# A state-space layer on eight cores: a running sum moved behind two scans, and one slab's v made by GpSimd and ScalarE

## The chip, the cores and the metric

The kernel runs on the 8 cores of one Trainium2 chip. Each core computes 2,048 rows of the output, and the cores don't talk to each other. The time is the device time of the slowest core, in microseconds. The profile is of the slowest core of one execution, core 2.

## What is computed

The input x has 16,384 rows (time steps) of 1,024 columns. It is normalised row by row, and three things are added up:

```python
xn = layernorm(x)
delta = softplus(xn @ Wd.T + bd)
a_pos = softplus(a_log) + 0.0001                 # 1024 x 16
# for each time step, each column d and each of 16 states n
state = exp(-delta * a_pos) * state + delta * b_param * xn
y = state.sum(-1)
attn = y @ Wo.T + bo
ffn = sqrt((xn @ cos(theta + theta_noise))**2 + (xn @ sin(phi + phi_noise))**2)
out = x + attn + ffn
```

The recurrence over time is the long part: 1,024 columns times 16 states, each a chain over all time steps.

## The kernel before

**Tiling.** A core holds its rows transposed: 128 columns of the model on the partitions, time along the free axis. Its 2,048 time steps are two passes of 1,024 (T), and the 1,024 columns are 8 slabs of 128. So there are 16 slabs (s = 0 to 15; 8 to 15 are the second pass). Slabs 0 and 15 are cut in two halves of 512 steps, which makes 18 units u. In each unit 16 scans run, one for each state n. Scan Q = 16 u + n is one instruction on VectorE (`scan_state`, L553). It reads abar = exp(-delta * a_pos), made by ScalarE (`abar_exp`, L696) up to four scans ahead, and v = delta * xn, which is the same for all 16 scans of a unit. It writes a ring of six tiles (grot). TensorE multiplies each with a diagonal matrix of b_param and sums over n in PSUM (L964).

**Where v lies.** v is a PSUM tile (vps) of 1,024 columns. For most slabs (the tuple `BY_POOL`, slabs 2 to 7 and 9 to 15) GpSimd makes it, in place of xn in SBUF (`v_product`, L1121), in step n = 11 of the unit before. The scan n = 0 of such a slab reads that SBUF tile. ScalarE copies it to vps once the last scan of the unit before is done (`v_copy`, L703), and scans 1 to 15 read vps. For the others, slabs 0, 1 and 8, VectorE makes v straight into vps between two scans (`vmult`, L504).

**The lead-in.** A core needs the state at its first time step. It computes it from the 128 steps ahead of its own rows: for slab 0 with four short scans (L514), for slabs 1 to 7 from sums. ScalarE makes the seven lead-in deltas (L650, L653) in obuf. GpSimd multiplies them with xn (`lead_v`, L1079). VectorE then runs one running sum along time over all seven (L606, 903 columns, restarted by a mask for each slab). Per slab s GpSimd then multiplies that with the decay rates (`lead_a`, L1094), ScalarE takes the exponential of 2,048 columns (`lead_exp`, L666), GpSimd multiplies and folds (`lead_mul` L1100, `lead_fold` L1105, `lead_fold2` L1110), and VectorE sums the rest to win, the first state (`sum_lead`, L523). Scan n = 0 of slab s waits for win.

**The order of the work** is written out by hand. Every engine walks through Q = 16 to 287, and tables say what stands behind or ahead of which scan: `LEAD_A`, `LEAD_E`, `LEAD_V`, `LEAD_F`, `LEAD_G` and `LEAD_S` for the lead-in steps of slabs 1 to 7, `NOISE_AT` for GpSimd's additions of theta and its noise (L1136). After odd scans of the first pass GpSimd copies the last column of two grot tiles to gcar (`keep_pair`, L1129). These are the carries to the second half or pass. Scan Q may overwrite tile Q mod 6 only when the copy that covers scan Q - 6 is done. So the copies stand in GpSimd's queue among its long instructions, and scans wait for them.

```python
if q >= GR:
    e.wait_ge(ymm, q - GR + 1)
    if carries((q - GR) // 16):
        e.wait_ge(gsave, saved_by(q - GR))
```

The places of the change are two. The first is the start of unit 1 (Q = 16), where VectorE waits for `lead_v` and runs L606. The second is the step from unit 1 to unit 2 (Q = 31 to 33), where slab 1 begins.

Of the kernel before, what the change touches and what calls it, by code (L numbers as in the profile page):

```python
# [29 lines left out]
def unit_of(s):  # L30

    return 0 if s == 0 else s + 1


def vs_of(s):

    return s + 2

BY_POOL = tuple(range(2, 8)) + tuple(range(9, 16))


def vs_dve(s):

    return vs_of(s) - len([k for k in BY_POOL if k <= s])

# [25 lines left out]
LEAD_V = {23: 1, 39: 2, 52: 3, 65: 4, 77: 5, 92: 6, 105: 7}  # L73
LEAD_F = {25: 1, 41: 2, 54: 3, 67: 4, 80: 5, 94: 6, 107: 7}
LEAD_G = {26: 1, 42: 2, 55: 3, 68: 4, 81: 5, 95: 6, 108: 7}
LEAD_S = {30: 1, 45: 2, 58: 3, 71: 4, 84: 5, 98: 6, 111: 7}


KEPT = 6
# [58 lines left out]
def _build():  # L138
# [20 lines left out]
    with es:  # L159
# [200 lines left out]
        def wait_v(e, s):  # L360

            if s in BY_POOL:
                e.wait_ge(vpl, BY_POOL.index(s) + 1)
                e.wait_ge(vcp, BY_POOL.index(s) + 1)
                e.wait_ge(scan, 16 * unit_of(s) + 1)
# [113 lines left out]
        def _(e):  # L479
# [15 lines left out]
            def vmult(s, c0, c1, done, before):  # L495
                par = (s % 2) * T
                e.wait_ge(spL, done)
                if before:
                    e.wait_ge(scan, before)
                if s == 8:  # L500
                    e.wait_ge(xw, 8)
                elif s == 0:
                    e.wait_ge(xev_a, 5 if c0 == 0 else NS0)
                e.tensor_tensor(out=vps[:, c0:c1], in0=delta[:, par + c0:par + c1],  # L504
                                in1=xn_slab(s, c0, c1), op=ALU.mult).then_inc(vmul, 1)
# [15 lines left out]
            def sum_lead(s):  # L521
                e.wait_ge(wf2, s)
                e.tensor_reduce(out=win[:, s * NST:(s + 1) * NST], in_=aw3[:, :, 0:32],  # L523
                                op=ALU.add, axis=mybir.AxisListType.X).then_inc(wred, 1)

            def scan_state(u, n):
                p, s, c0, c1 = UNITS[u]
                q = 16 * u + n
                ab, g, dt = (q % 4) * T, (q % GR) * T, s % 8
                e.wait_ge(aexp, q + 1)  # L530
                if n == 0:
                    if s in BY_POOL and u != 17:
                        e.wait_ge(vpl, BY_POOL.index(s) + 1)
                    elif s not in BY_POOL:
                        e.wait_ge(vmul, {0: 1, 1: 2}.get(u, vs_dve(s)))
                    if p == 0 and u != 1:
                        e.wait_ge(wred, s + 1)
# [4 lines that stand above are left out]
                if u in (1, 17):  # L542
                    e.wait_ge(gsave, saved_by(q - 16))
                if p == 0 and u != 1:
                    first = win[:, s * NST + n:s * NST + n + 1]
                else:
                    first = gcar[:, dt * NST + n:dt * NST + n + 1]
                v = vps[:, c0:c1]
                if s in BY_POOL and n == 0 and u != 17:
                    v = xn_slab(s, c0, c1)  # L550
                elif s in BY_POOL and n == 1:
                    e.wait_ge(vcp, BY_POOL.index(s) + 1)
                e.tensor_tensor_scan(out=grot[:, g + c0:g + c1], data0=abar[:, ab + c0:ab + c1],  # L553
                                     data1=v, initial=first,
                                     op0=ALU.mult, op1=ALU.add).then_inc(scan, 1)
# [44 lines left out]
            for u in range(1, NU):  # L600
                p, s, c0, c1 = UNITS[u]
                for n in range(NST):
                    if u == 1 and n == 0:
                        e.wait_ge(vwm, 1)
                        e.wait_ge(mk_set, 2)
                        e.tensor_tensor_scan(out=dtw2, data0=msk, data1=dtw2, initial=0.0,  # L606
                                             op0=ALU.mult, op1=ALU.add).then_inc(csum, 1)
                    scan_state(u, n)
                    if 16 * u + n in LEAD_S:
                        sum_lead(LEAD_S[16 * u + n])  # L610
                    if 16 * u + n == STAT_END + 1:
                        e.wait_ge(rs_set, 1)
                        e.tensor_tensor(out=nr8[:], in0=nm8[:], in1=rs8[:], op=ALU.mult).then_inc(nr_set, 1)
                if 1 <= u <= 15 and s + 1 not in BY_POOL:
                    vmult(s + 1, 0, T, vs_of(s + 1), 16 * (u + 1))
# [698 lines left out]
```

## Time and profile before

| | us |
|---|---|
| median of 3 runs | 648.14 (647.95 to 650.25) |
| the profiled execution | 647.61 |
| its span on the slowest core | 646.1 |
| spans of the eight cores | 643.0 to 646.1 |
| busy: VectorE / ScalarE / TensorE / GpSimd | 617.6 / 517.7 / 426.5 / 374.7 |

The span runs from the first to the last instruction on the core; the execution's time is 1.5 us longer. The names of engines in the rows are PE (TensorE), DVE (VectorE), ACT (ScalarE), POOL (GpSimd) and SP (SyncE). In the timelines each row has the start in us from the span's start, how long it lasts, the engine, the line, the operation, the tile it writes and those that it reads, the shapes, and how many instructions the row merges. In brackets stands how long the engine had been idle, and who ended that. An instruction's row reaches a little, some 0.07 us, into the next one's.

### The profile page before, as it was taken

How to read it: one execution, taken by the hardware profiler on the slowest of the kernel's cores; microseconds unless marked ns; L12 is line 12 of the kernel's file. 1: busy time of each engine (PE TensorE's matmuls, PEld its weight loads, DVE VectorE, ACT ScalarE, POOL GpSimd, SP SyncE). 2: the span in 40 equal slices, each digit the busy share in tenths (PEclk: the TensorE clock that was granted, in tenths of full speed). 3: DMA queues.
4: the chain of work that ended last, by engine and by line, in shares of the span. 5: the costliest groups of instructions: out<-in, count | busy, mean ns of one | idle time of the engine just before them, and what ended most of it. 6: DMA issues, size and time to landing. Idle time of an engine off the chain costs nothing.

```text
span 646.1 us, 7691 instructions; the slowest of 8 cores (643.0 to 646.1 us)
## 1 busy us (share of the span) xinstructions
PE 426.5 (66%) x1750; PEld 174.5 (27%) x1784; DVE 617.6 (96%) x355; ACT 517.7 (80%) x600; POOL 374.7 (58%) x326
## 2 busy tenths in 40 slices
PE   2474554633667676654896869797797879776762
PEld 1362110100112121232432323242342424232220
DVE  4988999999999999999999999999999999999993
ACT  2966889889999999787687897987786977986870
POOL 2856969699756797887256654533242554741320
PEclk9877775565759778988899998999898989999977
DMA  8899046644292216295324431553536351336997
GB/s 231 216 230 276 1 110 180 165 131 155 74 220 74 82 65 190 62 210 126 83 77 119 143 101 62 112 89 66 98 67 97 65 115 49 85 70 91 153 193 208
DMA packets 36300, 79.81 MB, mean 124 GB/s; under 512 B 11424, under 2 KB 11680, under 8 KB 36256
## 3 DMA queue, kind: packets, MB, share of 16 engines
q1 hardware_dynamic: 28480, 56.11, 27.8%
q0 software_dynamic: 7488, 23.07, 23.4%
q8 instruction: 16, 0.26, 0.2%
q14 instruction: 28, 0.23, 0.1%
q10 hardware_dynamic: 288, 0.14, 0.1%
HBM read 68.82 MB, written 23.07 MB: 142 GB/s over the span
## 4 chain that ended last, share of the span: by engine, by line
DVE 33%; ACT 26%; issue 24%; PE 11%; POOL 2%; DVEq 1%; DMA 1%; ACTq 0%; POOLq 0%
DVE grot L553 31%; ACT abar L696 15%; PE yp L964 3%; PE F L938 2%; ACT sq L731 2%; PE F L947 1%; PE F L923 1%; PE F L892 1%; ACT cos_bf L722 1%; ACT y_st L717 1%; DMA sq<-xin 1%; PE F L880 1%; ACT sq L736 1%; ACT delta L683 1%; ACT yhi L661 1%
## 5 line engine op out<-in xcount | busy, mean ns | idle before, releaser
L696 ACT ACTIVATE abar<-delta,nega 128x1024 f32<-128x1024 f32 (+1 forms) x288 | 292.9, 1044 | 56.6 <-DVE grot L553 54.9
L553 DVE TENSOR_TENSOR_SCAN grot<-abar,gcar,vps 128x1024 bf16<-128x1024 f32 (+1 forms) x153 | 293.3, 1994 | 1.0 <-ACT abar L696 1.0
L964 PE MATMUL yp<-grot,dgr 128*128 128x512 bf16 x496 | 177.8, 432 | 165.4 <-DVE grot L553 138.8
L553 DVE TENSOR_TENSOR_SCAN grot<-abar,win,vps 128x1024 bf16<-128x1024 f32 (+1 forms) x122 | 257.7, 2178 | 2.4 <-ACT vps L703 1.3
L964 PEld LDWEIGHTS yp<-grot,dgr 128*128 128x128 bf16 x512 | 43.7, 101 | 275.1 <-issue 254.0
L1149 POOL TENSOR_TENSOR sq<-sq 128x512 f32<-128x512 f32 x32 | 44.9, 1402 | 63.0 <-ACT sq L731 62.9
L892 PE MATMUL F<-xnbf,wd_bf 128*128 128x512 bf16 x238 | 69.2, 416 | 5.2 <-ACT sq L731 3.7
L1129 POOL COPY gcar<-grot 128x2 bf16<-128x2 bf16 x80 | 24.0, 300 | 82.3 <-DVE grot L553 82.2
L1154 POOL TENSOR_TENSOR xh<-xh,sq 128x512 f32<-128x512 f32 x32 | 42.0, 1312 | 48.0 <-ACT sq L738 47.4
L923 PE MATMUL F<-cos_bf,xnbf 128*128 128x512 bf16 x171 | 52.8, 436 | 7.9 <-ACT sq L731 5.1
L923 PE MATMUL F<-sin_bf,xnbf 128*128 128x512 bf16 x175 | 44.9, 379 | 0.1
L1143 POOL TENSOR_TENSOR xh<-xh,bot 128x512 f32<-128x512 f32 x32 | 41.9, 1308 | 0.1
L892 PEld LDWEIGHTS F<-xnbf,wd_bf 128*128 128x128 bf16 x240 | 25.1, 106 | 41.0 <-issue 18.9
L938 PE MATMUL F<-wo_st,y_st 128*128 128x512 bf16 x122 | 32.3, 391 | 5.4 <-ACT sq L731 5.2
L1100 POOL TENSOR_TENSOR yhi<-yhi,xn 128x2048 f32<-128x2048 f32 x7 | 31.7, 4526 | 2.7 <-ACT yhi L666 2.6
L731 ACT ACTIVATE sq<-F 128x1024 f32<-128x1024 f32 x32 | 32.1, 1004 | 0.0
L1121 POOL TENSOR_TENSOR xn<-delta,xn 128x1024 f32<-128x1024 f32 x13 | 31.2, 2401 | 0.0
L677 ACT ACTIVATE delta<-F,csts 128x1024 f32<-128x1024 f32 x15 | 16.6, 1105 | 17.4 <-PE F L892 17.4
L923 PEld LDWEIGHTS F<-cos_bf,xnbf 128*128 128x128 bf16 x176 | 18.8, 109 | 36.3 <-issue 22.2
L1094 POOL TENSOR_TENSOR yhi<-obuf,nega 128x2048 f32<-128x2048 f32 x7 | 25.3, 3621 | 5.3 <-DVE win L523 2.8
L923 PE MATMUL F<-cos_bf,xn 128*128 128x512 bf16 x78 | 20.8, 387 | 4.0 <-ACT sq L731 3.7
L923 PEld LDWEIGHTS F<-sin_bf,xnbf 128*128 128x128 bf16 x176 | 17.1, 97 | 21.0 <-issue 0.4
(131 smaller groups left out, 579.2 us busy)
## 6 DMA issues: line engine op xcount, KB each, us to landing
dgr<-dgm POOLq DMA_DIRECT2D x16, 512.0 KB, 6.8
xh<-xin SPq DMA_DIRECT2D x32, 256.0 KB, 4.2
out<-xh SPq DMA_DIRECT2D x32, 256.0 KB, 2.6
out<-obuf POOLq DMA_DIRECT2D x16, 512.0 KB, 7.0
wo_st<-xin SPq DMA_DIRECT2D x8, 512.0 KB, 11.0
y_st<-xin SPq DMA_DIRECT2D x6, 512.0 KB, 6.4
obuf<-xin SPq DMA_DIRECT2D x5, 512.0 KB, 11.4
xn<-xkeep SPq DMA_DIRECT2D x10, 256.0 KB, 2.9
```

What stands on the lines that cost most here:

```text
L553: e.tensor_tensor_scan(out=grot[:, g + c0:g + c1], data0=abar[:, ab + c0:ab + c1], data1=v, initial=first, op0=ALU.mult, op1=ALU.add).then ...
L696: e.activation(out=abar[:, ab + c0:ab + c1], in_=delta[:, par + c0:par + c1], func=AF.Exp, scale=nega[:, dt * NST + n:dt * NST + n + 1]).t ...
L731: e.activation(out=sq_t[j % 2], in_=job_buf(("F", j))[:], func=AF.Square).then_inc(sqr, 1)
L892: t = e.matmul(b[:, o:o + 512], wd_bf[:, (s % 8) * 1024 + k * P:(s % 8) * 1024 + (k + 1) * P], xnbf[:, k * T + c0:k * T + c0 + 512], start ...
L923: t = e.matmul(b[:, part * 512:(part + 1) * 512], x, (cos_bf, sin_bf)[part][:, k * 1024 + h * 512:k * 1024 + (h + 1) * 512], start=(k == 0 ...
L938: t = e.matmul(b[:, h * 512:(h + 1) * 512], y_slab(k)[:, i * P:(i + 1) * P], wo_bf[:, k * 1024 + h * 512:k * 1024 + (h + 1) * 512], start= ...
L964: t = e.matmul(yp[:, a:a + 512], dgr[:, (s % 2) * 2048 + n * P:(s % 2) * 2048 + (n + 1) * P], grot[:, g + a:g + a + 512], start=(n == 0), ...
L1100: e.tensor_tensor(out=aw3, in0=aw3, in1=xnw[:, s * P:(s + 1) * P].unsqueeze(1).broadcast_to([P, NST, P]), op=ALU.mult).then_inc(wml, 1)
L1121: e.tensor_tensor(out=x, in0=delta[:, (s % 2) * T:(s % 2 + 1) * T], in1=x, op=ALU.mult).then_inc(vpl, 1)
L1143: e.tensor_tensor(out=xh_of(j), in0=xh_of(j), in1=bot[:, h * 512:(h + 1) * 512], op=ALU.add).then_inc(xbo, 1)
L1149: e.tensor_tensor(out=s2[:, 0:512], in0=s2[:, 0:512], in1=s2[:, 512:1024], op=ALU.add).then_inc(ssum, 1)
L1154: e.tensor_tensor(out=xh_of(j), in0=xh_of(j), in1=sq_t[j % 2][:, 0:512], op=ALU.add).then_inc(macc, 1)
```

## The change

L606 is issued behind scans 16 and 17 and not ahead of scan 16. Slab 1 joins `BY_POOL`. GpSimd makes its v (L1121) at Q = 27, ScalarE copies it (L703) ahead of the abar of scan 35, and VectorE's L504 for slab 1 goes. Scan 32 then reads v from SBUF, and scan 33 waits for the copy. VectorE sums slab 1's lead-in (L523) behind scan 31, and not behind scan 30.

```diff
-BY_POOL = tuple(range(2, 8)) + tuple(range(9, 16))
+BY_POOL = tuple(range(1, 8)) + tuple(range(9, 16))
...
-LEAD_S = {30: 1, 45: 2, 58: 3, 71: 4, 84: 5, 98: 6, 111: 7}
+LEAD_S = {31: 1, 45: 2, 58: 3, 71: 4, 84: 5, 98: 6, 111: 7}
...
                 for n in range(NST):
-                    if u == 1 and n == 0:
+                    if u == 1 and n == 2:
                         e.wait_ge(vwm, 1)
                         e.wait_ge(mk_set, 2)
                         e.tensor_tensor_scan(out=dtw2, data0=msk, data1=dtw2, initial=0.0,
```

On VectorE, from the last scans of unit 0 to the first of slab 1 (the scans and L606 are named SCALAR_TENSOR_TENSOR here; gcar, win are the first states; - is before, + is after):

```order
 L504 TENSOR_TENSOR vps<-delta,xn 128x512
+L553 SCALAR_TENSOR_TENSOR grot<-abar,gcar,vps 128x512 x2
 L606 SCALAR_TENSOR_TENSOR obuf<-yhi,obuf 128x903
-L553 SCALAR_TENSOR_TENSOR grot<-abar,gcar,vps 128x512 x15
+L553 SCALAR_TENSOR_TENSOR grot<-abar,gcar,vps 128x512 x14
 L523 TENSOR_REDUCE win<-yhi 128x16
-L553 SCALAR_TENSOR_TENSOR grot<-abar,gcar,vps 128x512
-L504 TENSOR_TENSOR vps<-delta,xn 128x1024
-L553 SCALAR_TENSOR_TENSOR grot<-abar,win,vps 128x1024 x14
+L553 SCALAR_TENSOR_TENSOR grot<-abar,win,xn 128x1024
+L553 SCALAR_TENSOR_TENSOR grot<-abar,win,vps 128x1024 x13
```

L606 has two scans ahead of it. Slab 1's L504 is gone, and its first scan reads xn, where v now stands.

On GpSimd, at Q = 26 to 29, behind the second fold of slab 1's lead-in:

```order
 L1129 COPY gcar<-grot 128x2
 L1110 TENSOR_TENSOR yhi<-yhi 128x16x32
+L1121 TENSOR_TENSOR xn<-delta,xn 128x1024
 L1129 COPY gcar<-grot 128x2
 L1136 TENSOR_TENSOR sq<-sq 128x1024
```

The product stands ahead of the copy of the carries of scans 26 and 27, and the addition of noise comes right behind that copy, as before.

## Rows read from the trace of the kernel before

**Rows 1.** The page, busy time, share of the span and instructions.
```profile
PE 426.5 (66%) x1750; PEld 174.5 (27%) x1784; DVE 617.6 (96%) x355; ACT 517.7 (80%) x600; POOL 374.7 (58%) x326
```

**Rows 2.** Waits of VectorE: total us, times, longest us.
```profile
DVE bn L483 <- DMA sq<-xin: 5.9, 1, 5.9
...
DVE obuf L606 <- POOL xn L1079: 2.2, 1, 2.2
DVE sq L621 <- PE F L947: 2.1, 1, 2.1
DVE grot L553 <- ACT abar L696: 1.6, 3, 0.7
```

**Rows 3.** Timeline of VectorE from L606 to the scans of slab 1.
```profile
57.17 2.04 DVE L606 TENSOR_TENSOR_SCAN obuf<-yhi,obuf 128x903 f32<-128x903 f32 x1 [2.20 <-POOL xn L1079]
59.13 17.65 DVE L553 TENSOR_TENSOR_SCAN grot<-abar,gcar,vps 128x512 bf16<-128x512 f32 x15
76.70 0.66 DVE L523 TENSOR_REDUCE win<-yhi 128x16 f32<-128x512 f32 x1
77.28 1.27 DVE L553 TENSOR_TENSOR_SCAN grot<-abar,gcar,vps 128x512 bf16<-128x512 f32 x1
78.66 2.40 DVE L504 TENSOR_TENSOR vps<-delta,xn 128x1024 f32<-128x1024 f32 x1
81.37 31.44 DVE L553 TENSOR_TENSOR_SCAN grot<-abar,win,vps 128x1024 bf16<-128x1024 f32 x14 [0.31 <-POOL gcar L1129]
```

**Rows 4.** Timeline of ScalarE, three rows of unit 1.
```profile
54.85 2.54 ACT L696 ACTIVATE abar<-delta,nega 128x512 f32<-128x512 f32 x4
...
64.62 1.90 ACT L666 ACTIVATE yhi<-yhi 128x2048 f32<-128x2048 f32 x1
...
70.37 1.04 ACT L683 ACTIVATE delta<-delta 128x1024 f32<-128x1024 f32 x1
```

**Rows 5.** Timeline of GpSimd over units 1 and 2.
```profile
55.09 1.91 POOL L1079 TENSOR_TENSOR xn<-obuf,xn 128x896 f32<-128x896 f32 x1
59.48 3.61 POOL L1094 TENSOR_TENSOR yhi<-obuf,nega 128x2048 f32<-128x2048 f32 x1 [2.48 <-DVE obuf L606]
63.03 0.19 POOL L1129 COPY gcar<-grot 128x2 bf16<-128x2 bf16 x1
64.03 0.19 POOL L1129 COPY gcar<-grot 128x2 bf16<-128x2 bf16 x1 [0.81 <-DVE grot L553]
...
73.64 0.18 POOL L1129 COPY gcar<-grot 128x2 bf16<-128x2 bf16 x1
...
75.04 0.18 POOL L1129 COPY gcar<-grot 128x2 bf16<-128x2 bf16 x1
75.18 2.35 POOL L1136 TENSOR_TENSOR sq<-sq 128x1024 f32<-128x1024 f32 x1
...
79.92 1.18 POOL L1129 COPY gcar<-grot 128x2 bf16<-128x2 bf16 x1
...
95.04 0.18 POOL L1129 COPY gcar<-grot 128x2 bf16<-128x2 bf16 x1 [1.94 <-DVE grot L553]
```

**Rows 6.** Timelines of GpSimd and ScalarE: product and copy of slab 2's v.
```profile
107.67 2.35 POOL L1121 TENSOR_TENSOR xn<-delta,xn 128x1024 f32<-128x1024 f32 x1
109.96 0.19 POOL L1129 COPY gcar<-grot 128x2 bf16<-128x2 bf16 x1
...
117.98 1.03 ACT L703 ACTIVATE vps<-xn 128x1024 f32<-128x1024 f32 x1 [1.09 <-DVE grot L553]
```

**Rows 7.** Timelines of GpSimd and VectorE at first scans of slabs 2 and 4.
```profile
114.85 3.62 POOL L1094 TENSOR_TENSOR yhi<-obuf,nega 128x2048 f32<-128x2048 f32 x1
117.80 2.81 DVE L553 TENSOR_TENSOR_SCAN grot<-abar,win,xn 128x1024 bf16<-128x1024 f32 x1
118.40 2.19 POOL L1129 COPY gcar<-grot 128x2 bf16<-128x2 bf16 x1
...
192.88 2.32 DVE L553 TENSOR_TENSOR_SCAN grot<-abar,win,xn 128x1024 bf16<-128x1024 f32 x1
```

## The prediction

> **What bounds the kernel now.** I read the page's busy line first: VectorE is busy 617.6 of 646.1 us, 96% [rows 1]. The next engine, ScalarE, stands at 80%. The reader should see that only about 28 us of VectorE are idle in all. The waits by engine come second: of VectorE's idle time 5.9 us lie in front of the first statistics, waiting for the first load, 2.2 us in front of L606, and 2.1 us in the tail [rows 2]. All waits for ScalarE's decay factors (abar) together are 1.6 us. So VectorE sets the end. Whatever VectorE is spared before the tail arrives at the end, unless a later wait takes it. The timeline of VectorE over the two places that change comes third [rows 3], and the timelines of ScalarE and GpSimd beside it [rows 4, 5].
>
> I number the scans 0 to 287: scans 16 to 31 are the second half of slab 0 (512 columns), and scan 32 is the first of slab 1 (1,024 columns). VectorE waits 2.20 us for GpSimd's lead-in product, runs the running sum at 57.17, and starts scan 16 only at 59.13. The abars of scans 16 to 19 had been made from 54.85 on [rows 4], so scan 16 was held by the order alone. At 78.66 VectorE makes slab 1's v in 2.40 us (L504), and scan 32 starts at 81.37.
>
> **Part 1, the running sum behind scans 16 and 17.** The first abar of the four is done at 54.85 + 2.54 / 4 = 55.49, say 55.57 with its last results written (an estimate, 0.08 us more). A hand-over between engines costs about 0.17 us: the product on GpSimd ends at 55.09 + 1.91 = 57.00 [rows 5], and L606 starts at 57.17. So scan 16 starts at 55.74. Fifteen scans take 76.70 - 59.13 = 17.57 us, 1.171 us each. Two of them end their slots at 58.08, when the product has been ready for 1.1 us. The sum occupies 59.13 - 57.17 = 1.96 us, so scan 18 starts at 60.04, where it now starts at 59.13 + 2.34 = 61.47. That is **1.43 us earlier**. The ends are 0, if scan 16 could not start before 57.17 after all, and 2.20 us, the whole wait.
>
> What is late next is GpSimd. The sum's result comes at 58.08 + 2.04 = 60.12, and lead_a (L1094) starts 0.27 us behind, at 60.39, which is 0.91 us later than now. Behind it on GpSimd's queue stand the copies of carries (L1129) that scans six places on wait for. The first is done by 60.39 + 3.55 + 0.19 = 64.13, and scan 22 needs it at 60.04 + 4.68 = 64.72, so it fits. Now GpSimd idles 0.81 us before the second copy, since scan 19 is not done [rows 5]. With scan 19 done at 62.5 this idle goes, and the queue ends up only 0.10 us later than now. The copy that now starts at 73.64 is done by about 73.9, and scan 30 wants it at 60.04 + 12 × 1.171 = 74.09. That is a margin of 0.2 us, thin, but the wait of the next part swallows any miss. ScalarE's lead_exp (L666, 1.90 us) must wait for lead_a until 64.1 and is done at 66.1, and GpSimd wants it at 66.8: no cost. The sum of slab 1's lead-in (L523), moved one scan back, is 0.6 us of VectorE before and after.
>
> **Part 2, slab 1's v on GpSimd and ScalarE.** Taken from VectorE: L504. Added to GpSimd: one product, which occupies 109.96 - 107.67 = 2.29 us where slab 2 has it now [rows 6]. Added to ScalarE: one copy of 1.03 us [rows 6], in a stretch in which ScalarE waits for the scans, so it costs nothing. No DMA is added or moved.
>
> The product stands behind the second fold (L1110) and in front of the carry copy that now starts at 75.04. Scan 32 waits for both. The product starts at 75.04 + 0.10 = 75.14. Its delta is there, since the logarithm of delta (L683) ends at 71.41 [rows 4]. The copy then runs at 77.43 to 77.61, and scan 32 may go at 77.78. VectorE is there earlier: scan 31 frees it at 60.04 + 14 × 1.171 = 76.43, and L523 takes 0.58 us, so it is ready at 77.01. It waits 0.77 us.
>
> Now the place on which my number hangs. Directly behind that copy GpSimd starts the addition of noise (L1136, 2.35 us), 0.14 us after the copy's start [rows 5], that is at 77.57, before scan 32 can go. Scan 32 reads abar and v, both in SBUF, where other scans read v in PSUM. The rows show what this does. At 117.80 such a scan lasted 2.81 us against 2.32 alone: GpSimd's lead_a had until 118.47 to run, and the scan ended 2.14 us after that, at 120.61. The copy that GpSimd put behind lead_a lasted 2.19 us instead of 0.18, until the scan was done [rows 7]. L504 itself at 78.66 shows the same, 2.40 us with GpSimd's addition in front, and a 1.18 us copy behind it. So each waits for the other's whole instruction. The Trainium skill, page "SBUF — State Buffer", section "Who interferes with whom", says this in general: a VectorE instruction with two inputs in SBUF and a GpSimd instruction that reads SBUF exclude each other for the whole length of whichever came first. By that rule the gain of the whole change is the 1.6 us worked out here, and by a plain reading of the diff 3.6 us; the trace agrees, with its 2.81 and 2.19 us.
>
> So scan 32 is held until 77.57 + 2.35 = 79.92, ends at 82.06, and scan 33 starts 0.07 us before that, at 81.99. Now scan 33 starts at 81.37 + (31.44 - 0.07) / 14 = 83.61, an instruction starting some 0.07 us before the row of the one ahead ends. **All in all 1.62 us**, of which part 1 is 1.43: from VectorE's slot after scan 31 to scan 33 it was 83.61 - 78.45 = 5.16 us and becomes 81.99 - 77.01 = 4.98. The product's removal thus brings nearly nothing, since the noise addition is moved into its way.
>
> Behind that, GpSimd has the blocked copy, one more addition, lead_a for slab 2 and two additions to run, some 2 us behind its present order against VectorE. At the end of that stretch, at 95.04, it now waits 1.94 us for a scan [rows 5]. So it is back in step by then, and I charge nothing. All later events are started by scans, so they move with them.
>
> **The sum.** The profiled execution took 647.61 us with a span of 646.1. Less 1.6 this is 646.0. The median of the runs is 0.5 us above that execution, so I forecast **646.5 us**. The bounds of its terms (a hand-over of 0.1 to 0.4 us, part 1 kept or lost at scan 32) give this case 645.7 to 647.5.
>
> **The rivals.**
> *The scan does not wait for the noise addition.* Then scan 32 starts at 77.78, scan 33 at 80.02, the gain is 3.59 us and the time 644.5. For it: 0.2 us decide which of the two is first, and the scan at 192.88 lasted 2.32 us, unhindered [rows 7]. Against: the addition has nothing to wait for, and starts before the copy that releases the scan is even drained. Chance 0.12.
>
> *The gain is lost again.* A later wait that is not started by a scan takes it (VectorE waits for ScalarE later, 1.6 us in all, or in the tail, 2.1 us [rows 2]), or the product comes later than I think, from 77.0 on, since its delta or lead_exp is late. Time 648.1. For it: thin margins at three copies. Against: VectorE runs hundreds of us without a pause, and delta has 3.7 us to spare. Chance 0.11.
>
> *Slower: GpSimd keeps its turn.* If, at the end of the noise addition, the scan that waits is not served, GpSimd has all of this ready to run: a copy, the next addition, a copy, and lead_a for slab 2. With the slots read above, 0.15 + 2.30 + 0.15 + 3.62, scan 32 is held until about 86.1 instead of 79.9, and scan 33 starts at 88.1 instead of 83.6: 4.5 us slower, 652.7. It decides by who is served at the first boundary. Against it speak the copy of 2.19 us at 118.40 and the one of 1.18 us at 79.92 [rows 5, 7], which stood behind and had to wait. Chance 0.03.
>
> *The change doesn't do what it says* can't be had here: the order of the instructions shows both moves.
>
> **How the numbers follow.** Forecast 0.72, the three rivals 0.12, 0.11 and 0.03, and 0.02 for the rest. The likeliest gives 646.5. The range runs from 644.3, just under the first rival, to 648.2, just over the second. A measurement of this kernel can tell about 0.5%, 3.2 us, from no change. Faster by more than that needs 644.9 or less: 0.12. Slower by more: 0.04. Within: 0.84.
>
> **What would show it.** In the profile after: scan 16 near 55.7 and L606 near 58.1 without a wait in front; scan 18 near 60.0; a scan of slab 1 that reads v from SBUF, held to near 82.1 by an L1136 that began before it; a copy L1129 of about 2.2 us beside it; scan 33 near 82.0. If that scan lasts about 2.3 us and GpSimd's addition stands behind it, the first rival holds. If GpSimd's lead_a for slab 2 runs before scan 32 ends, the third does. If scan 33 is early but the end is not, the second does, and the waits of VectorE show where.

## The result, and the profile after

The changed kernel takes 646.85 us (median of 9 runs, 646.38 to 647.41); the kernel before took 649.1 us beside it (9 runs, 647.95 to 650.25). The ratio is 0.9969, with a 95% interval of 0.9960 to 0.9978: 2.0 us less, between 1.4 and 2.6. Timed once more beside the experiments (e0_change_again) it was 647.34 against 648.93 us, ratio 0.9974 (0.9965 to 0.9983), 1.7 us less, between 1.1 and 2.3. Gains in us are worked out from the ratio here; the medians of the first pair alone differ by 2.25 us. The forecast was 1.6 us less and 646.5 us. Of the profiled executions only that of e5_v_and_noise had a lower granted clock on some cores (0.79 to 0.80 on cores 4 to 7, 0.85 to 0.86 on the others), so of it only cores 0 to 3 are read.

The busy line of the page after (the slowest core is core 6) answers to [rows 1]:

```profile
PE 434.9 (67%) x1784; PEld 177.6 (28%) x1784; DVE 617.3 (96%) x354; ACT 518.7 (80%) x601; POOL 377.7 (59%) x327
```

VectorE has one instruction less and only 0.3 us less to do. L504's 2.40 us are gone, but the first scan of slab 1 now lasts 4.27 us in place of 2.24. The waits of VectorE, in the columns of [rows 2]:

```profile
DVE bn L483 <- DMA sq<-xin: 6.1, 1, 6.1
...
DVE sq L621 <- PE F L947: 2.1, 1, 2.1
DVE grot L553 <- ACT abar L696: 1.8, 3, 1.0
DVE grot L553 <- ACT vps L703: 1.8, 2, 1.3
```

The 2.2 us in front of L606 no longer stand there. 1.0 us of it came back as the wait of scan 16 for its abar. The timeline of VectorE after, over the stretch of [rows 3]:

```profile
54.22 0.67 DVE L504 TENSOR_TENSOR vps<-delta,xn 128x512 f32<-128x512 f32 x1
55.84 2.45 DVE L553 TENSOR_TENSOR_SCAN grot<-abar,gcar,vps 128x512 bf16<-128x512 f32 x2 [0.96 <-ACT abar L696]
58.21 2.02 DVE L606 TENSOR_TENSOR_SCAN obuf<-yhi,obuf 128x903 f32<-128x903 f32 x1
60.14 16.48 DVE L553 TENSOR_TENSOR_SCAN grot<-abar,gcar,vps 128x512 bf16<-128x512 f32 x14
76.55 0.65 DVE L523 TENSOR_REDUCE win<-yhi 128x16 f32<-128x512 f32 x1
77.83 4.27 DVE L553 TENSOR_TENSOR_SCAN grot<-abar,win,xn 128x1024 bf16<-128x1024 f32 x1 [0.63 <-POOL gcar L1129]
82.02 17.98 DVE L553 TENSOR_TENSOR_SCAN grot<-abar,win,vps 128x1024 bf16<-128x1024 f32 x8
```

And that of GpSimd beside it, which answers to [rows 5]:

```profile
60.49 3.61 POOL L1094 TENSOR_TENSOR yhi<-obuf,nega 128x2048 f32<-128x2048 f32 x1 [3.58 <-DVE obuf L606]
...
75.16 2.36 POOL L1121 TENSOR_TENSOR xn<-delta,xn 128x1024 f32<-128x1024 f32 x1
77.45 0.20 POOL L1129 COPY gcar<-grot 128x2 bf16<-128x2 bf16 x1
77.59 2.36 POOL L1136 TENSOR_TENSOR sq<-sq 128x1024 f32<-128x1024 f32 x1
79.89 2.19 POOL L1129 COPY gcar<-grot 128x2 bf16<-128x2 bf16 x1
82.04 2.35 POOL L1136 TENSOR_TENSOR xh<-xh 128x1024 f32<-128x1024 f32 x1
84.34 0.18 POOL L1129 COPY gcar<-grot 128x2 bf16<-128x2 bf16 x1
84.48 3.62 POOL L1094 TENSOR_TENSOR yhi<-obuf,nega 128x2048 f32<-128x2048 f32 x1
```

The reader should lay these two side by side. The noise addition begins at 77.59, and the scan of slab 1, released by the copy ahead of it, at 77.83, 0.24 us too late. The scan's row is 4.27 us long, of which 2.1 us are its own and the rest is the addition's: it ends at 82.10, 2.15 us after the addition (79.95). The copy of 0.2 us behind the addition lasts 2.19 us, as it must wait in turn. Not every scan is held so: the eight that follow read v from PSUM and take (17.98 - 0.07) / 8 = 2.24 us each, though GpSimd runs another addition and lead_a beside them.

The cores reach this place at times that differ by 3 us, since their first loads do. So all places below are given from the start of the 512-column L504 on the same core (54.30 in the profile before). Read from the timelines of all eight cores:

| us from L504 | before | after | forecast |
|---|---|---|---|
| L606 | +2.85 to +2.88 | +3.99 to +4.01 | +3.78 |
| scan 18 | +7.17 | +5.92 | +5.74 |
| scan 32 starts | +27.03 to +27.09 | +23.61 to +23.95 | +23.48 |
| scan 33 starts | +29.30 to +29.35 | +27.78 to +27.82 | +27.69 |
| first scan of slab 2 | +63.45 to +63.51 | +61.95 to +61.98 | |
| tail (first L621), median | +578.9 | +577.5 | |

(scan 18 from the cores of the two pages alone.) The gain is 1.5 us at scan 33 and at slab 2, and 1.4 in the tail. In e0_change_again scan 33 starts at +27.77 to +27.82 on seven cores and at +27.65 on one.

### The profile page after: what moved, and what is told of

It is laid out like the page before. It is cut to its first block, busy times and chain, and to the rows that moved or that the text cites. A ratio compares the mean times of both kernels' runs of the same rounds, so it can differ in the third digit from the quotient of the medians.

```text
span 645.6 us, 7729 instructions; the slowest of 8 cores (641.3 to 645.6 us)
## 1 busy us (share of the span) xinstructions
PE 434.9 (67%) x1784; PEld 177.6 (28%) x1784; DVE 617.3 (96%) x354; ACT 518.7 (80%) x601; POOL 377.7 (59%) x327
## 4 chain that ended last, share of the span: by engine, by line
DVE 31%; ACT 26%; issue 22%; PE 15%; POOL 2%; DMA 1%; DVEq 1%; ACTq 0%; POOLq 0%
DVE grot L553 28%; ACT abar L696 14%; PE yp L964 4%; PE F L923 3%; PE F L938 2%; PE F L892 2%; ACT sq L731 2%; PE F L947 1%; PE F L880 1%; ACT cos_bf L722 1%; ACT y_st L717 1%; DMA sq<-xin 1%; ACT sq L736 1%; ACT delta L683 1%; ACT L722 1%
## 5 line engine op out<-in xcount | busy, mean ns | idle before, releaser
L964 PE MATMUL yp<-grot,dgr 128*128 128x512 bf16 x512 | 184.2, 436 | 160.8 <-DVE grot L553 134.3
L964 PEld LDWEIGHTS yp<-grot,dgr 128*128 128x128 bf16 x512 | 44.0, 101 | 273.3 <-issue 251.6
L892 PE MATMUL F<-xnbf,wd_bf 128*128 128x512 bf16 x240 | 70.7, 422 | 5.1 <-ACT sq L731 3.7
L892 PEld LDWEIGHTS F<-xnbf,wd_bf 128*128 128x128 bf16 x240 | 25.6, 108 | 42.4 <-issue 21.7
L938 PE MATMUL F<-wo_st,y_st 128*128 128x512 bf16 x128 | 33.1, 390 | 5.2 <-ACT sq L731 5.2
L1121 POOL TENSOR_TENSOR xn<-delta,xn 128x1024 f32<-128x1024 f32 x14 | 33.6, 2398 | 0.0
L738 ACT ACTIVATE sq<-sq 128x512 f32<-128x512 f32 x32 | 20.1, 630 | 2.9
```

The lines of the kernel that those rows point to most:

```text
L892: t = e.matmul(b[:, o:o + 512], wd_bf[:, (s % 8) * 1024 + k * P:(s % 8) * 1024 + (k + 1) * P], xnbf[:, k * T + c0:k * T + c0 + 512], start ...
L938: t = e.matmul(b[:, h * 512:(h + 1) * 512], y_slab(k)[:, i * P:(i + 1) * P], wo_bf[:, k * 1024 + h * 512:k * 1024 + (h + 1) * 512], start= ...
L964: t = e.matmul(yp[:, a:a + 512], dgr[:, (s % 2) * 2048 + n * P:(s % 2) * 2048 + (n + 1) * P], grot[:, g + a:g + a + 512], start=(n == 0), ...
L1121: e.tensor_tensor(out=x, in0=delta[:, (s % 2) * T:(s % 2 + 1) * T], in1=x, op=ALU.mult).then_inc(vpl, 1)
```

## The experiments

Each kernel differs from the changed one by the edit shown. Ratios are to the kernel before, timed on the same chip (median 649.07 us beside e1 to e4, 648.93 beside e5 to e8).

**e1_sum_only: part 1 alone.**

```diff
-BY_POOL = tuple(range(1, 8)) + tuple(range(9, 16))
+BY_POOL = tuple(range(2, 8)) + tuple(range(9, 16))
```

> Only part 1: the running sum behind scans 16 and 17; slab 1's v stays with VectorE (L504). Measured from the start of the 512-column L504, scan 33 starts at +29.28 us before and at +27.80 with the whole change. My theory (GpSimd's noise addition blocks whatever VectorE runs with two SBUF inputs there, and GpSimd's queue sets the time of scan 32): L504 is ready at +23.1, is held by the addition until +23.4, ends at +24.5, scan 33 at +27.1, so 2.2 us under the kernel before and 0.7 us under the whole change, ratio near 0.9966. Rival, the two parts just add up (1.3 for the sum, 0.2 for v): scan 33 at +28.0, ratio 0.998.

Measured: 647.77 us, ratio 0.9983 (0.9973 to 0.9994). Scan 33 starts at +26.9 to +27.3 on five cores, as I expected, and at +29.5 on the other three, 0, 2 and 4. The expected ratio, 0.9966, was missed. The slowest core counts, and cores 2 and 4, two of the late three, have the longest spans (646.7 and 646.8 us). The timelines of VectorE and GpSimd on core 0 show what happened there:

```profile
76.43 3.40 DVE L504 TENSOR_TENSOR vps<-delta,xn 128x1024 f32<-128x1024 f32 x1
...
73.96 2.35 POOL L1136 TENSOR_TENSOR sq<-sq 128x1024 f32<-128x1024 f32 x1
76.26 0.18 POOL L1129 COPY gcar<-grot 128x2 bf16<-128x2 bf16 x1
76.40 2.34 POOL L1136 TENSOR_TENSOR xh<-xh 128x1024 f32<-128x1024 f32 x1
78.69 1.18 POOL L1129 COPY gcar<-grot 128x2 bf16<-128x2 bf16 x1
```

L504 came at 76.43, +23.52 from the first L504, and the second of the two additions had begun 0.03 us ahead, at 76.40. L504 waited for all of it. On core 5 the rows start only 0.01 us apart, and there VectorE was served first. Its L504 lasts 1.23 us, and it is the addition that is held, 3.42 us long:

```profile
76.31 1.23 DVE L504 TENSOR_TENSOR vps<-delta,xn 128x1024 f32<-128x1024 f32 x1
...
76.30 3.42 POOL L1136 TENSOR_TENSOR xh<-xh 128x1024 f32<-128x1024 f32 x1
```

On core 1 no scan had waited for its abar, L504 came at +22.93 while the first addition still ran, was served at its end, and lasted 1.61 us. A delay of 0.6 us is turned into one of 2.4. So the sum's move alone is a gain of 2.0 to 2.4 us or a loss of 0.2, by core. Of the two theories the one in which the parts add up (+28.0) fits no core.

**e2_v_only: part 2 alone.**

```diff
-                    if u == 1 and n == 2:
+                    if u == 1 and n == 0:
                         e.wait_ge(vwm, 1)
```

> Only part 2: slab 1's v by GpSimd and ScalarE; the running sum stands ahead of scan 16 as before. My theory: GpSimd's queue is what sets scan 32, and it is only 0.1 to 0.4 us ahead of that of the whole change, so scan 33 starts at about +27.6 us, 1.7 us under the kernel before, as good as the whole change though the 2.2 us wait at L606 is back (ratio near 0.9974). Rival, the parts add up: scan 33 at +29.1, ratio near 0.9997.

Measured: 647.33 us, ratio 0.9983 (0.9972 to 0.9994; the two medians alone would give 0.9973). Scan 33 starts at +27.48 to +27.63 on all eight cores, where I expected +27.6 and the rival +29.1. So part 2 alone brings scan 33 0.2 us earlier than both parts together. In the final time the two can't be told apart, since the intervals overlap.

**e3_noise_behind: the addition out of the way.**

```diff
-NOISE_AT = {20: 1, 29: 2, 31: 3, 35: 4, 36: 5, 43: 6, 44: 7, 45: 8,
+NOISE_AT = {20: 1, 32: 2, 34: 3, 35: 4, 36: 5, 43: 6, 44: 7, 45: 8,
...
                 e.wait_ge(ld_ns[pair], 16 * use)
+                if t == 2:
+                    e.wait_ge(scan, 33)
```

(The lines behind this edit are numbered 2 higher, so L1136 is L1138.)

> The whole change, with the noise addition that stood behind the carry copy (and the next one) moved behind scan 32, where it waits for that scan to be done. My theory: scan 32 starts at +23.6 and lasts 2.32 us instead of 4.27, scan 33 at +25.85, 1.95 us under the whole change and 3.4 us under the kernel before, ratio near 0.9947. GpSimd has time enough for the additions later. Rival, the long scan is due to something else (PSUM, the copy by ScalarE, the product still landing): the scan stays near 4 us and nothing is gained.

Measured: 646.54 us, ratio 0.9967 (0.9954 to 0.9979). Where the addition was the suspect the theory holds on every core: scan 32 lasts 2.35 us, and scan 33 starts at +25.86 to +26.29. The timeline of VectorE on core 3, with the next first scan, slab 2's:

```profile
78.20 2.35 DVE L553 TENSOR_TENSOR_SCAN grot<-abar,win,xn 128x1024 bf16<-128x1024 f32 x1 [0.61 <-POOL gcar L1129]
...
114.63 3.48 DVE L553 TENSOR_TENSOR_SCAN grot<-abar,win,xn 128x1024 bf16<-128x1024 f32 x1
```

and of GpSimd:

```profile
109.92 2.35 POOL L1138 TENSOR_TENSOR sq<-sq 128x1024 f32<-128x1024 f32 x1
112.22 0.18 POOL L1129 COPY gcar<-grot 128x2 bf16<-128x2 bf16 x1
112.36 3.60 POOL L1094 TENSOR_TENSOR yhi<-obuf,nega 128x2048 f32<-128x2048 f32 x1
115.91 2.18 POOL L1129 COPY gcar<-grot 128x2 bf16<-128x2 bf16 x1
```

The final ratio that I expected, 0.9947, was missed. Of the 1.94 us that scan 33 comes earlier than with the change, 0.7 are lost at slab 2: GpSimd's lead_a there comes 1.24 us earlier than with the change (+57.77 against +59.01), and VectorE's scan 1.94. So slab 2's first scan met more of lead_a, and lasts 3.48 us (2.81 before, [rows 7]). Behind that slab 4 starts 1.25 us ahead of the change. Then ScalarE takes most of the rest. On cores 0, 2, 4 and 7 VectorE waits 0.4 to 0.5 us near 304 us for the copy of v, and on cores 1 and 3 it waits 0.7 to 0.9 us near 473 us for an abar; with the change one core waits at the first place and none at the second. All six wait another 0.7 us near 504 us, but so do seven cores with the change (0.5 to 0.7 us). The two cores that wait at none of these places, 5 and 6, reach their tail at +575.4 and +575.5, the six others at +577.0 to +577.6. The one core of the changed kernel that waits at none of them reaches it at +576.73: there the gain of 1.25 us at slab 4 arrives in full.

**e4_longer_block: a longer instruction in the way.**

```diff
-NOISE_AT = {20: 1, 29: 2, 31: 3, 35: 4, 36: 5, 43: 6, 44: 7, 45: 8,
+NOISE_AT = {20: 1, 32: 2, 34: 3, 35: 4, 36: 5, 43: 6, 44: 7, 45: 8,
...
-LEAD_A = {17: 1, 33: 2, 46: 3, 59: 4, 72: 5, 86: 6, 99: 7}
+LEAD_A = {17: 1, 28: 2, 46: 3, 59: 4, 72: 5, 86: 6, 99: 7}
```

> The whole change, with GpSimd's longer lead_a of slab 2 (3.6 us) put in the place of the noise addition (2.35 us) behind the carry copy of scans 26 and 27, and the addition behind it. My theory: the block lasts as long as the instruction that is in the way. Scan 32 starts at +23.6, lasts 5.5 us, scan 33 at +29.05, 1.25 us over the whole change, ratio to the kernel before near 0.999. Rival, the scan's length has nothing to do with what GpSimd runs: 4.27 us and +27.80 as before.

Measured: 648.53 us, ratio 1.000 (0.9991 to 1.001). The timelines of core 5, of VectorE and then of GpSimd:

```profile
76.41 5.55 DVE L553 TENSOR_TENSOR_SCAN grot<-abar,win,xn 128x1024 bf16<-128x1024 f32 x1 [0.61 <-POOL gcar L1129]
...
76.04 0.19 POOL L1129 COPY gcar<-grot 128x2 bf16<-128x2 bf16 x1
76.18 3.63 POOL L1094 TENSOR_TENSOR yhi<-obuf,nega 128x2048 f32<-128x2048 f32 x1
79.75 2.31 POOL L1129 COPY gcar<-grot 128x2 bf16<-128x2 bf16 x2
```

GpSimd's instruction is 1.27 us longer (3.63 against 2.36), and the scan's row is 1.28 us longer (5.55 against 4.27). Scan 33 is at +29.01 to +29.09 on five cores (expected +29.05), and at +29.36 to +29.59 on three, cores 1, 4 and 6. On these three scans had waited for abars, so L523 came later, and lead_a, which overwrites what L523 reads, waited for it: 0.32 us on core 6, where it starts at 76.42 and scan 32 at 76.51. What the change gains is gone.

**e5_v_and_noise: part 2 and the addition moved, the sum not moved.** The edit is that of e3_noise_behind together with that of e2_v_only.

> Part 2 with the noise addition moved behind scan 32, and the running sum back ahead of scan 16. My theory: without the addition in its way the removal of L504 is worth its own price. Scan 32 comes when VectorE is free, at +24.15 us, lasts 2.32 us, scan 33 at +26.45: 1.1 to 1.2 us under the kernel with part 2 alone (+27.60), and 0.55 us over the one with both parts and the addition moved (+25.87). So the sum's move, 1.3 us at scan 18, is worth only 0.6 us at scan 33, since GpSimd's queue sets scan 32 there. Rival: the sum's move is worth its full 1.3 us, scan 33 at +27.1.

Measured: 647.18 us, ratio 0.9972 (0.9961 to 0.9982). Scan 33 is at +26.73 to +26.87 on cores 0 to 3. The earliest is 0.87 us under part 2 alone, where 1.1 to 1.2 were expected. The size was off by 0.3: behind L523 VectorE waits another 0.24 us before scan 32 (the profile names TensorE's L964), which I had left out. Against e3_noise_behind the earliest is 0.87 us later too (26.73 against 25.86), so the sum's move is worth 0.87 us there, against 0.55 expected and 1.25 at scan 18.

**e7_two_noises_moved: slab 2's first scan freed as well.** Against e3_noise_behind (the "first kernel" in the expectation):

```diff
-NOISE_AT = {20: 1, 32: 2, 34: 3, 35: 4, 36: 5, 43: 6, 44: 7, 45: 8,
+NOISE_AT = {20: 1, 32: 2, 34: 3, 35: 4, 36: 5, 43: 6, 44: 7, 49: 8,
```

> The kernel with the addition behind scan 32, and one more addition (Q = 45) moved to Q = 49, so that GpSimd's lead_a of slab 3 is over before slab 2's first scan. There the first kernel lost 0.7 us of its 1.94: that scan lasted 3.48 us. My theory: it lasts 2.35 us now, scan 33 at +25.87, slab 2's first scan at +60.0, slab 4's at +134.7 (change: +137.03, first kernel: +135.8). If later waits take nothing the ratio to the kernel before is 0.9935; as each core now waits 0.5 to 0.9 us for ScalarE between 300 and 510 us in some executions, 0.994 to 0.996 is what I expect. Rival: the 3.48 us were not due to GpSimd, slab 4's first scan stays at +135.8.

Measured: 646.45 us, ratio 0.9947 (0.9935 to 0.9960). Slab 2's first scan lasts 2.32 to 2.33 us on every core, and slab 4's is at +134.60 to +134.99, as expected. So the 3.48 us were GpSimd's doing.

**e8_and_sines_earlier.** Against e7_two_noises_moved:

```diff
-SINES_AT = {36: (0, 3), 45: (3, 6), 54: (6, 9), 63: (9, 12), 74: (12, 16)}
+SINES_AT = {36: (0, 3), 45: (3, 6), 54: (6, 9), 62: (9, 12), 74: (12, 16)}
```

> As the kernel with two additions moved, and ScalarE's sines of Q = 63 one scan earlier, at Q = 62, since VectorE waits 1.27 us at slab 3 for ScalarE's copy of v, which stands behind them. My theory: ScalarE idles 1.7 us just ahead of the sines now, so they begin 2.8 us earlier, the copy is no longer late, and slab 4's first scan comes 1.2 us earlier still, at +133.5. Ratio near 0.992 to 0.994, the best of all here. Rival: another thing makes the copy late, or the scans at Q = 63 to 66 run out of abars, and nothing is gained.

Measured: **644.05 us, ratio 0.9922 (0.9907 to 0.9936)**, 5.1 us under the kernel before by the ratio, and faster than the changed kernel too. The timeline of VectorE on core 3 at the first scans of slabs 2 and 3:

```profile
112.88 2.31 DVE L553 TENSOR_TENSOR_SCAN grot<-abar,win,xn 128x1024 bf16<-128x1024 f32 x1
...
149.28 2.71 DVE L553 TENSOR_TENSOR_SCAN grot<-abar,win,xn 128x1024 bf16<-128x1024 f32 x1
151.92 9.03 DVE L553 TENSOR_TENSOR_SCAN grot<-abar,win,vps 128x1024 bf16<-128x1024 f32 x4
```

The wait of 1.27 us for ScalarE's copy behind slab 3's first scan is gone. Slab 4's first scan is at +133.23 to +133.59, 1.4 us earlier again.

## Why the prediction was right, and where it was off

**The bound.** VectorE sets the end, and what it is spared arrives there. The gain was 1.5 us at scan 33 and 1.4 in the tail, and the interval of the measured ratio, 1.4 to 2.6 us, holds both.

**The number.** That 646.5 us came so near to the measured 646.85 is partly luck. The forecast starts from 648.14 us, the median of three runs; beside the changed kernel the kernel before took 649.1. From there a gain of 1.6 gives 647.5, 0.65 us too much. The gain itself, 1.6 forecast against 2.0 and then 1.7 measured, is within both intervals.

**Part 1** was sized a little too large. Scan 16 starts 1.62 us behind L504, not 1.44: it starts at 55.84 on core 6, where the row of the abars starts at 54.76. With 0.72 us for the first of them, as ScalarE's single abars last, the hand-over takes some 0.36 us and not the 0.17 read from GpSimd's product. So scan 18 gains 1.25 us, not 1.43.

**The queue of GpSimd** came out as worked out: lead_a at 60.49, the product at 75.16, the copy at 77.45 and the addition at 77.59 (forecast 60.39, 75.14, 77.43, 77.57, for a core 0.08 us later). The 0.81 us of idle time ahead of the second carry copy did vanish. GpSimd first waits for a scan again 48.2 us behind L504, not at 40.7 as I had it (95.04), and nothing was lost by that: slab 2's first scan lasts 2.8 us as before.

**The margins.** I watched three copies of GpSimd, and it was another engine that was late on most cores: on six of the eight scan 28 waits 0.28 us for ScalarE's abar. I had not costed this. It changed nothing, since VectorE had 2.8 us in hand (77.13 to 79.95) ahead of the end of the addition. Those cores start scan 32 at up to +23.95 and not at +23.61, and all eight start scan 33 at +27.78 to +27.82.

**The block by the noise addition**, on which the number hung, is shown from four sides. Taken away, the scan lasts 2.35 us (e3_noise_behind). Made longer by 1.27 us, it makes the scan longer by 1.28 (e4_longer_block). L504 in the place of the scan is blocked just so (e1_sum_only, core 0). And where VectorE is served first, GpSimd's addition is the one that lasts longer (core 5). In e4_longer_block it was another instruction of GpSimd on other tiles, so no result that the scan needs explains the wait. The rival in which the scan does not wait is out, as is that in which GpSimd keeps its turn: in every timeline shown the waiting instruction runs ahead of the copy that stands next in GpSimd's queue. That only a VectorE instruction with both inputs in SBUF is held agrees with the scans from PSUM, which are not. Whether GpSimd must read SBUF for it no run here tried.

**The two parts don't add up.** Part 2 alone gives 1.7 us at scan 33, both give 1.5. Part 1 alone gives 2.0 to 2.4 or a loss of 0.2. With part 2 in and the addition in its place, scan 32 ends behind that addition, whose time is set by GpSimd's queue. I wrote that the removal of L504 brings nearly nothing behind part 1. It is as true that the sum's move brings nothing behind part 2, which I did not say: the split of 1.43 and 0.2 us was one of two ways to count.

**Later waits.** I charged nothing for them, which held for this change: 1.4 of 1.5 us reach the tail. Seven cores then wait for an abar near 504 us where five did before. With 1.9 us more (e3_noise_behind) it would not have held.

**What stays open.** On the cores with the wait near 504 us TensorE is behind with a product that ScalarE needs: for it (L892) ScalarE waits 3.81 us on core 3 of the changed kernel and 2.26 us on core 5. After a wait of 2.59 us for ScalarE, six of its matmuls (L938) last 2.72 us on core 3 and 1.46 on core 5. These are the windows of core 3 and of core 5 (columns: busy us and instructions of each engine, granted clock, DMA share, GB/s):

```profile
489.00:492.00 3.00, 2.79 (x7) 1.02 (x8) 3.00 (x2) 1.88 (x2) 2.48 (x2) 0.50 0.67 116
...
489.00:492.00 3.00, 3.00 (x16) 1.34 (x15) 3.00 (x2) 1.89 (x2) 2.06 (x2) 1.00 0.68 86
```

Core 3 was granted 0.50, the lower level of 1.2 GHz, and core 5 the full 2.4 GHz. VectorE of core 3 then waits 0.58 us, and that of core 5 not at all. It is so on every core of the nine profiled executions other than that of e5_v_and_noise. On 58 cores the granted clock falls to 0.50 at some point between 430 and 446 us behind L504, and all of them wait 0.46 to 0.72 us for an abar 446 to 454 us behind it. The other 14 keep 1.00, and none of them waits there. The two go together, but no run here was made to test which causes which. Why the clock falls on one core and not on the other after the same wait of TensorE no run settles.

## What to carry to other kernels

Before an instruction is moved on VectorE, read what GpSimd runs at that moment, and whether the instruction takes two inputs from SBUF. If it does, it cost in these runs its own time plus the rest of whatever GpSimd had begun, so a short step beside a long GpSimd instruction is a gamble of the long one's length. A gain upstream of such a meeting is swallowed up to it. It comes out only when the other engine's queue is put in order as well: here, moving three additions and one group of three sines by a few scans brought 3.3 us more than the change did (644.05 against 647.34 us on one chip). And when two moves meet at one wait, they must be timed apart and together, since the parts don't add up.

## What the hardware showed that I had not expected

A meeting of the two engines can split the cores of one execution in two groups. In e1_sum_only identical programs differ by up to 2.6 us at scan 33. On core 0 L504 missed its turn by 0.03 us, and on core 5 it had it with rows 0.01 us apart. A scan that waits for GpSimd ends 2.15 us after it, 0.2 us less than the 2.35 us that it lasts alone, so part of its start may be done while it waits; no run here separates that from where the profile sets the ends of rows.
